# Another sequence of the same instructions on four engines in a kernel of experts, mixer and attention

## The diff under test

The tables get other numbers, so that pieces of work stand in another order on each engine; in the mixer's ring `yoff` comes ahead of `u2`; the filler products are placed anew, 20 for 24 early and 33 for 41 late. A copy in the generator of VectorE's high probabilities becomes a reduction over one element, but its list `DVE_PHI` is empty, so that neither is emitted. Only a part of the table is shown; nearly all of its rows change by zero to a few units.

```diff
-        MIX_ORDER = ["dt", "bc", "xc", "cum", "g", "seg0", "seg1", "u2", "yoff", "yd", "hnT", "my"]
+        MIX_ORDER = ["dt", "bc", "xc", "cum", "g", "seg0", "seg1", "yoff", "u2", "yd", "hnT", "my"]
...
-            "latehi": [38.0, 42.56, 45.41, 48.26, 51.6, 55.03, 59.12, 60.74, 62.36],
-            "latelo": [39.62, 46.32, 48.01, 52.32, 54.01, 56.73, 60.74, 64.33, 66.61],
+            "latehi": [38.66, 42.43, 47.72, 51.06, 57.03, 58.82, 60.44, 65.72, 97.03],
+            "latelo": [42.23, 54.33, 59.6, 63.56, 65.25, 69.51, 76.02, 89.75, 105.92],
...
-            "mu2": [54.86, 75.45],
-            "gelu": [56.5, 76.33],
+            "mu2": [54.36, 75.94],
+            "gelu": [55.26, 76.82],
...
-            "myoff": [55.63, 77.43],
-            "hm": [58.44, 79.96],
+            "myoff": [53.87, 74.98],
+            "hm": [57.49, 79.53],
...
-        IDLE_EARLY = [(8.708, 2), (11.383, 6), (12.603, 4), (14.198, 12)]
-        IDLE_LATE = [(151.948, 2), (153.348, 3), (158.883, 7), (163.443, 2), (165.518, 2), (169.563, 3), (173.723, 9), (179.463, 4),
-                     (181.808, 3), (183.558, 4), (185.908, 2)]
+        IDLE_EARLY = [(8.098, 4), (11.193, 16)]
+        IDLE_LATE = [(154.468, 1), (158.363, 4), (160.093, 3), (164.593, 6), (166.453, 3), (170.133, 1), (173.633, 2), (177.918, 4),
+                     (180.263, 3), (182.013, 4), (184.473, 2)]
...
-                        dve.tensor_copy(phi[:, n % PRING, :], pt[:, n % PTRING, :]).then_inc(S["phi_dve"], 1)
+                        dve.tensor_reduce(phi[:, n % PRING, :], pt[:, n % PTRING, :].unsqueeze(2), AX, ALU.max).then_inc(S["phi_dve"], 1)
```

More of the change, by code:

```diff
@@ L358, in build @@
-            "latelo": [39.62, 46.32, 48.01, 52.32, 54.01, 56.73, 60.74, 64.33, 66.61],
[L359 to L374, removed]
[9 rows of a table removed]
-            "act": [10.55, 12.35, 18.99, 20.74, 22.76, 25.93, 37.32, 39.47, 41.27, 44.03, 49.73, 54.76, 78.1, 80.92, 84.0, 90.35, 91.89,
[11 rows of a table removed]
-            "hhi": [19.48, 20.21, 22.23, 26.2, 28.72, 33.01, 40.74, 42.03, 44.52, 53.56, 58.27, 58.8, 84.49, 85.87, 87.33, 92.65, 95.3,
[3 rows of a table removed]
@@ L400, in build @@
-            "hlo": [20.16, 21.28, 23.07, 26.88, 31.2, 34.08, 41.9, 43.02, 45.2, 55.61, 58.95, 60.07, 85.17, 86.55, 88.01, 93.33, 95.98,
[3 rows of a table removed]
-            "down": [22.14, 23.72, 33.9, 34.56, 35.44, 36.1, 42.68, 48.3, 49.46, 58.06, 59.72, 60.57, 86.37, 88.14, 88.8, 94.22, 97.14,
[3 rows of a table removed]
-            "fsum": [36.66, 61.29, 98.51, 113.68],
-            "v": {10: 51.66, 11: 55.18, 42: 189.57, 43: 193.3, 44: 196.86, 45: 200.07, 46: 203.94},
-            "gate": {24: 115.76, 25: 117.68, 26: 119.6, 27: 121.86, 28: 123.63, 29: 126.61, 30: 128.7, 31: 131.09, 32: 132.8, 33: 135.07,
[3 rows of a table removed]
@@ L414, in build @@
-            "mbias": [41.22, 65.93],
-            "mdt": [43.34, 67.1],
-            "dts": [43.73, 67.67],
-            "mpow": [44.21, 68.21],
-            "mexp": [46.88, 69.28],
-            "dts2": [48.47, 70.81],
-            "mbc": [43.49, 67.25],
-            "bcc": [45.05, 68.78],
-            "bcv": [45.56, 69.29],
-            "mxc": [45.02, 68.56],
-            "xcb": [47.86, 71.4],
-            "xv": [48.81, 72.14],
-            "mcum": [48.96, 71.27],
-            "ed": [51.5, 71.88],
@@ L428, in build @@
-            "mg": [50.78, 72.02],
-            "gm": [52.27, 73.44],
-            "goff": [54.09, 73.9],
-            "trid": [49.61, 50.68, 71.27, 72.34],
-            "seg": [51.6, 53.12, 73.58, 74.59],
-            "decay": [53.07, 54.27, 74.66, 75.67],
-            "mt": [53.96, 55.52, 75.63, 77.19],
-            "mu2": [54.86, 75.45],
-            "gelu": [56.5, 76.33],
-            "myd": [56.26, 77.93],
-            "xsd": [51.75, 73.58],
-            "myoff": [55.63, 77.43],
-            "hm": [58.44, 79.96],
@@ L441, in build @@
-            "hstats": [60.19, 82.17],
-            "hrstd": [62.34, 83.36],
-            "hn": [63.68, 84.49],
-            "hnT": [64.46, 85.27],
-            "hnTc": [65.58, 86.4],
-            "my": [66.21, 87.03],
-            "madd": [67.33, 88.15],
-            "bias": [137.15, 166.32],
-            "project": [139.42, 171.3],
-            "values": [143.15, 169.23],
-            "vcopy": [143.71, 172.99],
-            "vlo": [144.66, 174.05],
-            "rope": [140.96, 172.84],
-            "sum": [142.3, 174.55],
@@ L455, in build @@
-            "qkhi": [143.04, 175.29],
-            "qklo": [144.05, 176.3],
-            "spread0": [141.39, 173.22],
-            "spread1": [145.55, 177.04],
-            "shi": [145.99, 177.48],
-            "slo": [146.87, 178.58],
-            "qcopy": [147.53, 179.24],
-            "kcopy": [147.97, 179.68],
-            "first": [149.23, 150.09, 151.61, 155.15, 155.48, 158.02, 180.94, 181.8, 183.55, 186.72, 187.05, 190.09],
-            "reduce": [150.25, 151.39, 153.89, 155.61, 156.75, 159.01, 182.29, 183.43, 185.46, 187.29, 188.43, 191.08],
@@ L465, in build @@
-            "second": [157.0, 161.26, 164.74, 165.07, 167.35, 169.56, 188.57, 191.61, 195.59, 195.92, 198.79, 200.92],
-            "exp": [157.99, 162.25, 165.36, 167.2, 169.31, 171.15, 189.56, 192.6, 196.23, 198.07, 200.43, 202.27],
-            "exphi": [160.19, 163.17, 166.28, 168.39, 170.23, 172.07, 190.48, 193.52, 197.15, 199.51, 201.35, 203.68],
-            "plo": [161.26, 164.24, 167.35, 169.46, 171.54, 175.16, 191.55, 194.75, 198.93, 200.58, 202.66, 204.75],
-            "pv": [163.44, 166.42, 168.62, 172.61, 173.72, 176.43, 196.91, 197.52, 200.31, 203.1, 205.39, 206.02],
@@ L470, in build @@
-            "negate": [153.14, 160.68, 184.71, 192.35],
-            "maxT": [153.34, 162.12, 184.91, 193.28],
-            "maxcopy": [154.46, 164.09, 186.03, 194.44],
-            "norm": [177.25, 206.84],
-            "heads": [178.36, 207.95],
-            "oTa": [178.84, 208.9],
-            "mixed": [179.46, 209.49],
-            "add": [180.82, 210.45],
+            "whi": [5.2, 8.06, 12.6, 17.61, 18.6, 19.63],
+            "wlo": [7.04, 9.38, 16.42, 18.98, 20.59, 23.87],
+            "rhi": [7.94],
@@ new lines, in build @@
+            "rlo": [8.2],
+            "mixhi": [28.5],
+            "mixlo": [29.92],
+            "tap": [27.1, 29.09, 31.08, 33.73],
+            "taphi": [31.3, 31.67, 33.29, 36.39],
+            "taplo": [32.19, 33.0, 36.34, 42.14],
+            "rate": [39.67],
+            "latehi": [38.66, 42.43, 47.72, 51.06, 57.03, 58.82, 60.44, 65.72, 97.03],
+            "latelo": [42.23, 54.33, 59.6, 63.56, 65.25, 69.51, 76.02, 89.75, 105.92],
+            "weights_hi": [34.26],
+            "weights_lo": [35.36],
@@ new lines, in build @@
+            "stats": [4.9, 11.92, 37.86, 61.24, 67.71, 87.94, 99.05, 114.12, 133.75, 160.29, 179.74, 209.73],
+            "rstd": [6.04, 13.06, 39.0, 62.89, 68.84, 89.08, 100.18, 115.57, 134.89, 162.17, 180.88, 210.86],
+            "shift": [6.79, 15.54, 40.21, 63.65, 70.08, 89.83, 100.94, 116.33, 135.7, 162.92, 183.02, 211.62],
+            "xn": [7.16, 15.91, 40.62, 64.02, 70.45, 90.21, 101.31, 116.87, 136.51, 163.41, 183.4, 211.99],
+            "T": [8.1, 16.84, 41.55, 64.95, 71.38, 91.14, 102.24, 118.6, 137.48, 164.34, 184.47, 213.26],
@@ new lines, in build @@
+            "xhi": [8.6, 17.34, 42.16, 65.45, 71.88, 91.64, 103.11, 119.1, 137.98, 165.11, 185.09, 213.76],
+            "xlo": [9.04, 18.64, 42.61, 65.88, 72.98, 92.07, 103.58, 121.67, 138.41, 168.24, 185.52, 214.19],
+            "logits": [9.5, 19.11, 73.97, 92.53, 104.37, 122.81, 191.04, 214.88],
+            "top": [9.99, 21.81, 74.36, 93.02, 106.9, 123.65, 193.22, 215.27],
+            "pow": [10.97, 25.99, 75.35, 94.83, 109.76, 126.14, 196.52, 217.4],
+            "index": [10.98, 26.83, 75.81, 94.81, 109.1, 125.78, 195.63, 217.34],
@@ new lines, in build @@
+            "weights": [12.92, 27.92, 77.37, 96.1, 111.19, 127.87, 200.2, 220.91],
+            "parts": [15.07, 31.52, 79.52, 98.24],
+            "gatesT": [16.52, 37.16, 81.84, 99.83],
[9 rows of a table added]
+            "act": [10.54, 12.08, 19.14, 21.88, 23.48, 29.0, 38.17, 40.13, 41.67, 44.43, 49.19, 53.44, 78.59, 81.41, 86.09, 88.35, 90.99,
[11 rows of a table added]
+            "hhi": [20.48, 21.01, 23.98, 25.6, 26.96, 33.94, 43.9, 44.92, 45.81, 54.2, 54.73, 58.5, 85.08, 86.58, 91.91, 92.44, 94.93,
[3 rows of a table added]
+            "hlo": [21.2, 22.32, 24.87, 26.66, 32.86, 34.41, 45.82, 51.52, 53.21, 55.93, 57.05, 58.97, 85.76, 87.26, 92.59, 93.71, 95.61,
[3 rows of a table added]
@@ new lines, in build @@
+            "down": [23.26, 24.8, 26.0, 33.07, 36.17, 36.83, 53.21, 57.26, 57.92, 58.58, 59.24, 59.9, 88.78, 89.44, 93.69, 94.47, 96.56,
[3 rows of a table added]
+            "fsum": [37.39, 60.77, 98.1, 113.65],
+            "v": {10: 51.31, 11: 55.01, 42: 188.14, 43: 191.87, 44: 194.68, 45: 198.85, 46: 202.1},
```

(65 more changed lines are left out.)

## The computation

```python
x = x + 0.5 * L0_ffn(ln(x))    # 16 experts, inner width 88, top 2 by softmax
x = x + L0_attn(ln(x))         # mixer: conv over 4 taps, segment sums, states, gelu gate, norm
x = x + 0.5 * L0_ffn(ln(x))
x = x + 0.5 * L1_ffn(ln(x))    # shared expert + 8 experts, width 256, top 2 by sigmoid
x = x + L1_attn(ln(x))         # 16 heads of 8, rotary, ALiBi, causal softmax
x = x + 0.5 * L1_ffn(ln(x))

# an expert
h = silu(x @ W1) * (x @ W3);  out = out + gate * (h @ W2)
# the mixer's end
u2 = gelu(u @ W_in2.T);  h = u2 * Y;  out = norm(h) @ W_in3.T
```

## Baseline

| | |
|---|---|
| time, median of 3 runs | 254.99 us (254.14 to 255.72) |
| the profiled execution: its time, its span on the slowest core | 254.14 us, 252.1 us |
| spans of the 8 cores | 248.7 to 252.1 us |
| TensorE products busy | 229.0 us (91%) |
| VectorE, ScalarE, GpSimd busy | 178.6 (71%), 150.5 (60%), 134.1 us (53%) |
| chain that ended last | PE 49%, DVE 22%, ACT 10%, issue 7%, DVEq 5%, POOL 3%, DMA 3% |

### Its profile

One profiled execution on the slowest core, in us unless ns is written; L12 is line 12 of the kernel. 1 busy time (PEld: TensorE's weight loads), 2 busy tenths in 40 slices (PEclk: granted clock), 3 DMA queues, 4 the chain that ended last, 5 costly groups with the idle time before them and its releaser, 6 DMA issues.

```text
span 252.1 us, 6513 instructions; the slowest of 8 cores (248.7 to 252.1 us)
## 1 busy us (share of the span) xinstructions
PE 229.0 (91%) x2477; PEld 173.9 (69%) x2477; DVE 178.6 (71%) x536; ACT 150.5 (60%) x258; POOL 134.1 (53%) x148
## 2 busy tenths in 40 slices
PE   6797999998398879989999999998999999999993
PEld 2456667977285757759898788555575587889892
DVE  2597976586557877887867867983177888777763
ACT  3375356999736745375665546349802599964550
POOL 3134544998964154557656553326601087966462
PEclk9999999999859999999999999999599999999999
DMA  6997796000000005000000000000000000000000
GB/s 160 275 360 163 174 297 254 3 1 0 1 3 0 0 3 168 3 0 4 0 4 3 0 3 0 3 3 1 3 3 0 3 0 4 3 4 3 20 0 23
DMA packets 7022, 12.28 MB, mean 49 GB/s; under 512 B 2256, under 2 KB 5072, under 8 KB 6480
## 3 DMA queue, kind: packets, MB, share of 16 engines
q1 hardware_dynamic: 6128, 10.48, 14.2%
q10 hardware_dynamic: 864, 1.40, 2.2%
HBM read 11.61 MB, written 0.26 MB: 47 GB/s over the span
## 4 chain that ended last, share of the span: by engine, by line
PE 49%; DVE 22%; ACT 10%; issue 7%; DVEq 5%; POOL 3%; DMA 3%; SPq 0%; ACTq 0%; POOLq 0%
PE set L1390 18%; PE bO L1443 10%; DVE work_mem L1093 3%; DVEq L921 3%; DVE stage_mem L1273 3%; DMA ident<-ident_dram 3%; PE set L1327 2%; PE set L1343 2%; PE set L1319 2%; DVE work_mem L1112 2%; DVE x L1141 2%; PE bT L1662 2%; PE set L1465 2%; PE set L1578 1%; DVE req L1068 1%
## 5 line engine op out<-in xcount | busy, mean ns | idle before, releaser
L663 POOL TENSOR_TENSOR work_mem<-work_mem 128x512 f16<-128x512 f32 (+1 forms) x60 | 68.0, 1137 | 49.7 <-ACT work_mem L822 49.2
L822 ACT ACTIVATE work_mem<-work_mem 128x512 f16<-128x512 f32 (+1 forms) x60 | 36.7, 616 | 32.1 <-DVE work_mem L1093 24.5
L813 ACT ACTIVATE work_mem<-set 128x512 f32<-128x512 f32 (+1 forms) x60 | 34.6, 576 | 21.0 <-PE set L1390 13.3
L1093 DVE TENSOR_TENSOR work_mem<-work_mem,set 128x512 f32<-128x512 f32 (+1 forms) x53 | 35.5, 670 | 14.4 <-PE set L1390 7.0
L1443 PE MATMUL bO<-w2F1hi,work_mem 128*128 128x128 f16 x288 | 27.9, 219 | 1.5 <-DVE x L1141 1.4
L728 POOL TENSOR_TENSOR seq_mem<-work_mem,seq_mem 128x1024 f16<-128x1024 f32 x8 | 17.0, 2132 | 17.4 <-ACT seq_mem L903 15.1
L631 POOL TENSOR_TENSOR rstd<-vpe,neghalf 128x2 f32<-128x2 f32 x12 | 8.5, 708 | 26.6 <-DVE vpe L981 26.6
L1443 PEld LDWEIGHTS bO<-w2F1hi,work_mem 128*128 128x128 f16 x288 | 19.9, 98 | 3.2 <-DVE x L1141 2.1
L1141 DVE SCALAR_TENSOR_TENSOR x<-bO,rgate,x 128x128 f32<-128x128 f32 x64 | 19.3, 344 | 2.5 <-PE bO L1443 2.2
L1112 DVE TENSOR_TENSOR work_mem<-work_mem,set 128x512 f32<-128x512 f32 (+1 forms) x24 | 15.3, 639 | 3.2 <-PE set L1425 2.3
L1443 PE MATMUL bO<-w2F0hi,work_mem 128*128 128x128 f16 x176 | 16.4, 219 | 0.7 <-POOL work_mem L663 0.6
(11 more groups left out here) (261 smaller groups left out, 583.4 us busy)
## 6 DMA issues: line engine op xcount, KB each, us to landing
conv_mem<-convw_dram SPq DMA_DIRECT2D x1, 2304.0 KB, 16.5
stage_mem<-w1g_dram SPq DMA_DIRECT2D x1, 1152.0 KB, 10.1
stage_mem<-w1u_dram SPq DMA_DIRECT2D x1, 1152.0 KB, 12.8
stage_mem<-w_dram SPq DMA_DIRECT2D x1, 1152.0 KB, 15.5
conv_mem<-spreadm_dram SPq DMA_DIRECT2D x1, 512.0 KB, 3.7
stage_mem<-w1g_dram SPq DMA_DIRECT2D x1, 448.0 KB, 9.9
stage_mem<-w_dram ACTq DMA_DIRECT2D x1, 448.0 KB, 11.1
stage_mem<-w1u_dram SPq DMA_DIRECT2D x1, 448.0 KB, 11.2
```

The costliest lines, as they stand in the source:

```text
L663: pool.tensor_tensor(ehh[1][:, g % HHDEEP, 0:w], eh[:, g % HDEEP, 0:w], ehh[0][:, g % HHDEEP, 0:w], ALU.subtract)\
L813: act.activation(eact[:, g % 2, 0:st.width], gate_bank[:, 0:st.width], func, scale=scale).then_inc(S["e_act_ready"], 1)
L822: act.activation(ehh[0][:, g % HHDEEP, 0:w], eh[:, g % HDEEP, 0:w], ACT.Copy).then_inc(S["e_hhi_ready"], 1)
L1093: return dve.tensor_tensor(dst, act_of(g), up, ALU.mult)
```

## Forecast, written ahead of the run

It took as bounds TensorE's wait for the mixer's chain (60 to 80 us) and busy TensorE with fillers in the attention (180 to 200 us). 255.0 - 1.5 - 0.9 = 252.6; about half given back: 253.8 us, range 250.8 to 257.0.

## Measured

Run time went down by 3.0%.

The kernel takes 247.28 us (median of 4 runs, 246.45 to 248.00) against 255.14 us before on the same chip: a ratio of 0.9695, 95% interval 0.9648 to 0.9742. It is 3% faster, 7.9 us.

The account below looks back on a forecast made before the run.

Parts of the forecast that it names:

- The mixer's chain leads over ScalarE's late conversions: First mixer, 60 to 80 us: one conversion pair fewer ahead of ScalarE's last high copy on the chain, 1.5 us gained.
- The other moves count as zero: Yoff ahead of u2, probabilities and steps of the experts: put at zero, since their arithmetic is the same.
- Eight fillers fewer are 0.9 us: Attention: fillers go from 41 to 33, worth 3.0 us; with a share of 0.31 on the chain, 0.9 us gained.
- Half is given back: Second expert layer: its first steps wait for all nine late conversions, so about half the gain is lost, leaving 253.8 us.
- Rival: fewer fillers: Attention: clock falls in one more stretch, 3.4 us of TensorE's work lost, 258 us; chance 0.16 for slower by over 1%.

## Afterwards

### Why the prediction was right in direction and wrong in size

The forecast was 253.8 us, with a range of 250.8 to 257.0 us; the kernel takes 247.3 us (255.1 before). The gain is 7.9 us and not 1.2.

The main cause is two gains that add up, and in each of them the parts that were tried alone brought nothing. With only the early part of the new sequence (up to the second kind of experts) the kernel was 1.3% faster, with only the late part 1.5%; together it is 3.05%. On all eight cores the first mixer, from its norm to the next, went from 25.6 to 23.4 us, and the steps and the attention from 120 to 170 us from 48.2 to 45.5 us. The early gain hangs on where the nine late weight conversions stand: with these alone put back in the changed kernel it took 250.2 us, 1.5% of the 3.05% gone; with these alone moved in the kernel before it took 257.0 us, 2.2 us more than before. The late gain is an order of experts' steps, scores and maxima together with fillers that fit it: with the old fillers in the changed kernel it took 252.4 us, no gain over the early part alone (251.3 us), and the new fillers in the kernel before brought nothing (254.6 us for 254.0). Which moves of the late order carry the gain was not separated.

Step by step:

- *The mixer's chain leads over ScalarE's late conversions, one pair fewer ahead of its last high copy gives 1.5 us, and the idle time of TensorE there can take it.* The place was right, the step was not. With the conversions moved and nothing else, the GELU ended 1.6 us earlier, counted from the mixer's norm, and the mixer still took 0.9 us longer. VectorE behind it needs the GELU and TensorE's products of the mixer. These had ended 0.2 us ahead of the GELU and came only 0.1 us earlier, so VectorE started 0.4 us earlier and not 1.5. Then it lost 1.3 us to a low conversion on GpSimd, for which the sum had no term: it had slipped ahead of an expert step that the next norm needs. In the whole change the GELU ends 2.3 and the products end 2.0 us earlier, and the conversion stands behind that step, so that 2.2 us are won.
- *The other moves count as zero, their arithmetic is the same.* This step failed, and it is the costliest. With the late weights' new places and without the other moves the kernel was 2.2 us slower (256.95 us): 0.9 us are lost in the first mixer as told, and 1.2 us to another conversion of 1.64 us on GpSimd, which slipped ahead of a norm's power by 0.01 in the table of the order. The other moves put both right. So no term of the sum could be put at zero because its own work is unchanged. And the late order, also put at zero, made 2.7 us around the first attention together with its fillers, and 1.8 us of them with the old ones, which it then lost behind it.
- *Eight fillers fewer are 0.9 us, by the fillers' share on the chain, 4.86 us in three pieces.* The chain had a fourth piece, 5.29 us in all, which would have made the term 1.0 us. It is wrong as a rule of proportion too. The new fillers alone in the kernel before gave nothing (254.55 us for 254.03), although only 1.6 to 2.7 us of them stood on the chain and not 4.5 to 5.3 us; the old ones in the changed kernel cost 5.1 us (252.42 us), with 7.0 to 8.3 us on the chain for 1.9 to 2.2 us. Their number gives no price, and neither does their time on the chain: when they left it in the old order, other work held it in their place.
- *Half is given back, since the last conversion runs among the steps of the second kind of experts.* It was not. The lead ahead of those experts, 2.5 us, was still 2.6 us at the next norm, 16 us later, with GpSimd busy for 7.5 of the 12 us from 100 to 112.
- *Rival: fewer fillers, and the clock of the attention falls in one more stretch, 258 us.* It did not. (The forecast with its 3.4 us more would have been 257.2 us.) After, three of eight cores show a low stretch in the attention, each losing 1.7 us of clock; before there were three as well, each losing 3.4 us. With the old 41 fillers in the new order there were seven. More fillers did not mean a higher clock.

The clock explains little of the gain: with equal lost clock, cores gained 5.4, 5.9 and 6.4 us. The mean lost clock fell from 5.5 to 4.3 us, which fits the rest of the 6.9 us by which the mean span fell. The time is that of the slowest core, though, and there a new stretch shows: core 2 after lost 3.4 of its 6.8 us between 18 and 27 us. Cores 0 and 5 lost 1.7 us there, and no core of the kernel before did. What brings it was not isolated.

### What to carry to other kernels

A table of order is one object: one entry that slipped ahead of another by 0.01 cost 1.2 us here, and the same nine places cost 2.2 us in one order and were needed for the gain in the other. So take no term from a moved piece alone. Follow every engine's queue ahead of the point where the chain ends, look what else the next engine waits for there and how little earlier it came, and ask ahead of which needed piece each piece of spare work now stands. Filler products belong into gaps of the order they are written for; when the order moves, place them anew, and price them by a run and not by their share of the chain. Where the cores of an execution differ, compare stretches between two fixed points of the program: these agreed within 0.15 us over eight cores where the spans differed by 3.8 us. Where a search has moved both, split the change by time first: here the two halves added up, and one move tried alone pointed the wrong way.

### What the runs showed of the hardware

In these executions the lower clock came in few sizes and not alike on all cores. Cores of one execution lost 1.7, 3.4, 5.1 or 6.8 us of clock in all (8.5 or 8.6 on one core in three of the experiments' kernels), and the spans follow: after, core 4 lost 1.7 us and took 241.9 us, core 6 3.4 us and 243.3 us, core 2 6.8 us and 245.7 us, with the same program. The stretch at 66 to 72 us comes behind a time in which TensorE had little to do (0.94 us busy from 66 to 69 us on core 2 after); the granted clock is 0.50 from 69 to 72 us, the level of 1.2 GHz. That TensorE runs at 1.2 GHz behind idle time and at 2.4 GHz when busy is stated in the Trainium skill ("TensorE: Matmul & The Clock Gate", section "What's actually happening"), and these windows agree. What such a stretch costs can be read between the second attention's norm and the next one: 19.6 us on the cores after with the full clock there and 21.0 us on those that lost 1.7 us of clock, 19.0 us before and 21.2 to 21.7 us on those that lost 3.4 us.

What I had not expected are the stretches from 174 to 183 us of the kernel before. On core 1, TensorE was busy 11.37 of the 12 us from 174 to 186, and yet its clock there averages 0.72:

```profile
174.00:186.00 12.00, 11.37 (x149) 7.12 (x148) 3.97 (x8) 7.59 (x11) 5.43 (x4) 0.72 0.00 1
```

Core 4 of the same execution ran that stretch at full clock, busy for 11.30 us. The 6 us ahead of the fall do not tell the cores apart either: from 171 to 177 us TensorE was busy for 4.56 us on core 1 and for 4.49 us on core 4.
